# Wide dot products on VectorE, and a unit's up-rows scaled there by one broadcast multiply instead of 16 ScalarE activations

## What was changed

The 16 multiply-and-accumulate instructions of a unit's dots become two wide multiplies of 8 rows each, with the query broadcast over the rows, and two wide sums along the features. The 16 activations that scaled the up-rows on ScalarE are removed together with `unit_scale` and all its calls; instead VectorE does one multiply of 16 x 128 elements, with `vu` broadcast along the features, right after it has computed `vu`. A new semaphore orders the steps of the dots.

```diff
-            def unit_scale(t, u, rows):
-                act.wait_ge(u_v, t * UNITS + (u + 1))
-                for k in range(UR):
-                    up = ring[0:rows, u, k, D:ROW]
-                    ins = act.activation(up, up, ACT.Copy, scale=vu[0:rows, u, k:k + 1])
-                ins.then_inc(u_up, 1)
-
...
@@ -1205,19 +1186,31 @@
 
             def unit_dots(t, j, u, rows, latest=None):
                 r = slice(0, rows)
+                ch = Chain(dve, u_dve, t * UNITS + u, U_STEPS)
                 dve.wait_ge(gathered[u], t * (UR * 16) + UR * 16)
                 if latest is not None:
                     dve.wait_ge(t_qrep, latest + 1)
-                dve.sem_inc(carried)
-                for k in range(UR):
-                    w = ring[r, u, k, 0:D]
-                    ins = dve.tensor_tensor_reduce(w, w, qrep[r, j, :], 1.0, 0.0, ALU.mult, ALU.add, xu[r, k:k + 1])
-                ins.then_inc(u_arg, 1)
+                half = UR // 2
+                for i in range(2):
+                    w = ring[r, u, i * half:i * half + half, 0:D]
+                    ch.did(tt(w, w, qrep[r, j, :].unsqueeze(1).to_broadcast([rows, half, D]), ALU.mult))
+                for i in range(2):
+                    ch.wait(1)
+                    sums = dve.tensor_reduce(xu[r, i * half:i * half + half], ring[r, u, i * half:i * half + half, 0:D],
+                                             AX.X, ALU.add)
+                    if i == 0:
+                        ch.did(sums)
+                    else:
+                        sums.then_inc(u_arg, 1)
+                ch.end()
 
             def unit_share(t, j, u, rows):
                 r = slice(0, rows)
                 dve.wait_ge(u_th, t * UNITS + (u + 1))
                 tt(vu[r, u, :], th[r], smh[r, j, u * UR:u * UR + UR], ALU.mult).then_inc(u_v, 1)
+                dve.wait_ge(u_v, t * UNITS + (u + 1))
+                up = ring[r, u, :, D:ROW]
+                tt(up, up, vu[r, u, :].unsqueeze(2).to_broadcast([rows, UR, D]), ALU.mult).then_inc(u_up, 1)
 
             def end_tile(t, g, j, rows):
                 r = slice(0, rows)
```

More of the change, by code:

```diff
@@ L208, in tower @@
         gathered = [sem(f"gathered{u}") for u in range(UNITS)]
+        u_dve = sem("u_dve")
         u_arg = sem("u_arg")
@@ L948, in step @@
                     unit_gelu(t0, 0, 128)
-                    unit_scale(t0, 0, 128)
                 if moe:
@@ L961, in step @@
                 if cur == NB:
-                    unit_scale(t0, 1, 128)
                     t_soft(t0 + 1, 128)
@@ L970, in step @@
                     experts(s - 2, moe, 3, 4)
-                if cur == NB:
-                    unit_scale(t0, 2, 128)
                 if att:
@@ L993, in step @@
                     l_values(s - 1, att)
-                if cur == NB:
-                    unit_scale(t0, 3, 128)
                 if nxt:
@@ L1000, in step @@
                     unit_gelu(t0 + 1, 1, rows)
-                    unit_scale(t0 + 1, 0, rows)
                 if moe:
@@ L1010, in step @@
                 if cur:
-                    unit_scale(t0 + 1, 1, rows)
-                if cur:
                     unit_gelu(t0 + 1, 2, rows)
@@ L1018, in step @@
                     t_soft(t0 + 2, 128)
-                if cur:
-                    unit_scale(t0 + 1, 2, rows)
                 if att:
@@ L1028, in step @@
                     pool_soft(s - 1, att)
-                if cur:
-                    unit_scale(t0 + 1, 3, rows)
                 if att:
@@ L1038, in tower @@
         A_SHORT, L_SHORT = 14, 39
-        A_STEPS, T_STEPS, L_STEPS, R_STEPS = 18, 76, 55, 13
+        A_STEPS, T_STEPS, U_STEPS, L_STEPS, R_STEPS = 18, 76, 3, 55, 13
         @block.vector
```

## What the kernel has to compute

```python
w_down = w_down_embed[indices]
w_up = w_up_embed[indices]
x = jnp.einsum('nd,nhkd->nhk', q_tok, w_down)
x = jax.nn.gelu(x)
vals = x * jax.nn.softmax(best_s, axis=-1)
out = jnp.einsum('nhk,nhkd->nd', vals, w_up)
```

## Baseline

| | us |
|---|---|
| median of 3 runs (lowest, highest) | 3661.28 (3655.36, 3663.44) |
| the profiled execution, its own time | 3655.95 |
| its span in the profile | 3654.2 |
| GpSimd busy | 2630.3 (72%) |
| TensorE busy | 2689.2 (74%) |
| VectorE busy | 2134.1 (58%) |
| ScalarE busy | 1983.3 (54%) |

### Its profile

The page is one execution under the profiler, slowest core; times in us unless marked ns, Lnnn a source line. Parts: engine busy times, 40 slices in busy tenths (PEclk is TensorE's granted clock), DMA queues, the critical chain, the costliest instruction groups (busy, mean ns, idle before and its releaser), DMA issues.

```text
span 3654.2 us, 44743 instructions
## 1 busy us (share of the span) xinstructions
PE 2689.2 (74%) x10589; PEld 1691.4 (46%) x10631; DVE 2134.1 (58%) x13273; ACT 1983.3 (54%) x5053; POOL 2630.3 (72%) x2772
## 2 busy tenths in 40 slices
PE   4455768777787867678787777878777877878688
PEld 2132535444454545445454544545444554545366
DVE  4345665565666565566656556665655666665543
ACT  1334555555556565555656555565655655555554
POOL 3777777777777777777777777777777777777740
PEclk7567878887878887888888788788887878878788
DMA  2234343444444444343444434343444444343420
GB/s 98 81 107 109 107 109 106 109 111 108 110 107 109 107 109 111 108 111 107 109 107 110 110 109 110 107 110 107 111 108 111 110 107 109 107 111 107 108 66 4
DMA packets 155446, 380.09 MB, mean 104 GB/s; under 512 B 50602, under 2 KB 66860, under 8 KB 154924
## 3 DMA queue, kind: packets, MB, share of 16 engines
q0 software_dynamic: 135168, 358.12, 36.9%
q1 hardware_dynamic: 20012, 19.10, 1.6%
HBM read 368.62 MB, written 2.79 MB: 102 GB/s over the span
## 4 chain that ended last, share of the span: by engine, by line
POOL 66%; issue 22%; PE 7%; DVE 2%; ACT 2%; DMA 1%; SPq 0%; POOLq 0%; DVEq 0%; ACTq 0%
POOL ring L456 66%; PE bank_x L679 1%; PE bank_u L533 1%; PE bank_x L675 1%; ACT ring L860 1%; PE bank_l L617 1%; PE bank_l L609 1%; PE bank_s L524 1%; DVE ring L1214 1%; ACT ht L921 0%; DMA ring<-in_table_dram,idx 0%; PE bank_l L605 0%; PE bank_l L571 0%; DVE i L1149 0%; DVE s L1144 0%
## 5 line engine op out<-in xcount | busy, mean ns | idle before, releaser
L456 POOL DMA_INDIRECT ring<-in_table_dram,idx x2752 | 2627.9, 955 | 892.7 <-issue 890.5
L1214 DVE CUSTOM_DVE_ANT_0 ring<-ring,bank_q 128x128 f32<-128x128 f32 (+1 forms) x2752 | 587.6, 283 | 719.8 <-DMA ring<-in_table_dram,idx 715.3
L860 ACT ACTIVATE ring<-ring,vu 128x128 f32<-128x128 f32 (+1 forms) x2752 | 820.7, 388 | 80.5 <-DVE vu L1220 80.5
L533 PE MATMUL bank_u<-ring,ident 128*128 128x512 f32 (+1 forms) x1376 | 757.3, 702 | 103.9 <-ACT ring L860 103.9
L675 PE MATMUL bank_x<-z3t,w_s 128*128 128x255 f32 (+1 forms) x1408 | 442.1, 449 | 236.1 <-ACT ht L921 236.1
L921 ACT ACTIVATE ht<-bank_x,b_s 128x255 f32<-128x255 f32 (+1 forms) x704 | 289.0, 463 | 447.4 <-PE bank_x L675 445.5
L533 PEld LDWEIGHTS bank_u<-ring,ident 128*128 128x128 f32 (+1 forms) x1376 | 310.3, 231 | 454.6 <-issue 328.7
L675 PEld LDWEIGHTS bank_x<-z3t,w_s 128*128 128x128 f32 x1408 | 296.3, 223 | 342.1 <-ACT ht L921 259.4
L679 PE MATMUL bank_x<-ht,w_s 128*128 128x255 f32 (+1 forms) x1408 | 355.2, 398 | 23.5 <-ACT ht L921 23.5
L679 PEld LDWEIGHTS bank_x<-ht,w_s 128*128 128x128 f32 x1408 | 279.8, 204 | 78.5 <-ACT ht L921 38.0
L524 PE MATMUL bank_s<-ck,qt_s 128*128 128x512 f32 (+1 forms) x344 | 254.0, 830 | 22.6 <-ACT qt_s L809 13.6
(11 more groups left out here) (197 smaller groups left out, 3506.8 us busy)
## 6 DMA issues: line engine op xcount, KB each, us to landing
ring<-in_table_dram,idx POOLq DMA_INDIRECT x2752, 3.2
w_s<-in_w_dram SPq DMA_DIRECT2D x2, 2048.0 KB
x_s<-in_xg_dram SPq DMA_DIRECT2D x21, 191.2 KB, 4.3
out_dram<-acc SPq DMA_DIRECT2D x21, 127.5 KB
h1p<-h SPq DMA_DIRECT2D x43, 42.5 KB
h<-h2p SPq DMA_DIRECT2D x43, 42.5 KB
ring<-in_pq_w_dram SPq DMA_DIRECT2D x1, 512.0 KB, 3.5
ring<-in_pkeys_dram SPq DMA_DIRECT2D x1, 512.0 KB, 4.1
```

Of the source, the lines that this page charges most:

```text
L456: pool.indirect_dma_start(ring[0:rows, u, k, :], None, table, bass.IndirectOffsetOnAxis(ap=idx[0:rows, j, c:c + 1], axis=0)).then_inc(gath ...
L533: ins = mm(U[0:rows, :], ident[0:rows, 0:rows], ring[0:rows, u, 4 * c:4 * c + 4, D:ROW], start=(u == 0 and c == 0), stop=(u == UNITS - 1 a ...
L860: ins = act.activation(up, up, ACT.Copy, scale=vu[0:rows, u, k:k + 1])
L1214: ins = dve.tensor_tensor_reduce(w, w, qrep[r, j, :], 1.0, 0.0, ALU.mult, ALU.add, xu[r, k:k + 1])
```

## Forecast, written ahead of the run

The prediction took GpSimd's gathers to bound the kernel: 270 us of holds added to that engine, VectorE's new work absorbed by slack, and perhaps 5 us off the tail, gave 3925 us, range 3800 to 4030.

## Measured

The edit cost 7.0% of the run time.

The changed kernel takes 3920.55 us (median of 8 runs, 3908.59 to 3922.28) against 3662.36 us before (8 runs, 3655.36 to 3665.59): a ratio of 1.0699, with a 95% interval of 1.0685 to 1.0713. That is 258 us more.

What follows compares the result with a forecast made beforehand.

Steps and rivals of the forecast that it cites:

- GpSimd bounds the kernel: GpSimd's 2752 gathers of 0.955 us and the 890.5 us of idle time before them make 3518 of 3654 us.
- Taking 16 activations per unit off ScalarE gains little: ScalarE's 820.7 us of scaling, which the change removes, lies off GpSimd's path, so freeing ScalarE should gain little.
- One gather of 1.45 us beside one VectorE addition with two SBUF inputs means that such an instruction holds a gather to its end: Gather at 1809.84 lasts 1.45 us instead of 0.95; the extra 0.5 us ends about when the VectorE addition does.
- a coincidence: Strongest opposing case: the 0.5 us was chance, gathers are not held, about 3645 us; chance of faster 0.04.
- The wide products, which read the query from PSUM, hold nothing: The new wide dots on VectorE read one operand from PSUM like the old dots, so no disturbance of gathers expected.
- A hold of 1.6 us for each unit, 270 us in all: Gathers starting inside the new VectorE scaling are held 1.6 us on average; for 172 units, 270 us on GpSimd.
- The two bounds, 0.95 and 2.2 us: Least and greatest hold per scaling: gathers start every 1.25 us, and the scaling occupies some 2.2 us.
- VectorE's new work, 460 to 690 us, barely fits into 720 us of slack: Wide dots and scaling add 2.7 to 4 us per unit on VectorE, fitting its 720 us slack and longer period.
- A shorter ScalarE queue takes perhaps 5 us from the tail: At the kernel's end, less queued ScalarE work was to save perhaps 5 us.

## Afterwards

### Why the prediction was right

The main cause of the loss: the new scaling on VectorE reads both its inputs, the gathered rows and the factors `vu`, from SBUF, and a gather that GpSimd starts during such an instruction takes longer, as if it stood still until the instruction is all but done (2.16 to 2.23 us into its 2.29 us). GpSimd issues gathers one after the other for almost the whole run and sets the kernel's pace, so every hold is added to the time. Gathers held inside 169 of the 172 scalings lost 251.9 us in the trace, and the kernel became 258 us slower. With `vu` moved to PSUM, and all else of the change kept, the holds were 0.1 us and the kernel took 3653.74 us, 0.9986 times the time before.

- *GpSimd bounds the kernel.* Right. The gathers' busy time rose by 261.4 us and the span by 263.8 us, and GpSimd's idle time stayed (892.7 and 893.0 us).
- *Taking 16 activations per unit off ScalarE gains little.* Right. ScalarE's busy time fell from 1983.3 to 1191.1 us. With the change's loss taken away (`vu` in PSUM, the wide dots kept), what is left of the gain is 0.14%.
- *One gather of 1.45 us beside one VectorE addition with two SBUF inputs means that such an instruction holds a gather to its end.* Right, though argued from a single instance, which might have been a coincidence. The trace of the kernel before holds more of the kind: of 14 gathers that were held inside one of these 0.69 us additions, 13 were let go 0.55 to 0.57 us after its start. In the kernel after, 168 gathers were let go 2.16 to 2.23 us after the start of the scaling that covered their start. The Trainium skill states the like in "SBUF — State Buffer", section "Who interferes with whom": a VectorE instruction with two SBUF inputs contends with a GpSimd instruction that reads SBUF. The run with `vu` in PSUM agrees (mean gather 953 ns, against 1050). Which of a gather's accesses is held, the reading of its indices `idx` or another, no run here shows.
- *The wide products, which read the query from PSUM, hold nothing.* Right. With the wide dots alone the kernel took 1.0017 times the time before, and the gathers averaged 958 ns.
- *A hold of 1.6 us for each unit, 270 us in all.* Nearly: 1.49 us for each scaling. The two bounds, 0.95 and 2.2 us, were sound (a gather always starts inside 2.2 us when gathers start every 1.25 us; the measured holds ran from 0.94 to 2.06 us). The mean lies a little below their middle and depends on where the scalings fall among the gathers: with the narrow dots kept, the same scaling held gathers for only 1.36 us each, and the kernel took 3903.33 us.
- *VectorE's new work, 460 to 690 us, barely fits into 720 us of slack.* The size was right (busy time rose by 579 us), the "barely" somewhat too cautious. With `vu` in PSUM VectorE was 75% busy, still waited 427.8 us for gathered rows, and GpSimd kept its pace (892.4 us idle). So only 292 us of the 719.8 us were used; the rest came out of other waits. Its waits for ScalarE's exponentials, for instance, fell from 86.0 to 32.5 us. The margin did shrink: of the chain of work that ended last, the gathers make 46% of the span there and VectorE 13%, against 66% and 2% before.
- *A shorter ScalarE queue takes perhaps 5 us from the tail.* Wrong, but small. From the end of the last gather to the end of the run it was 3654.22 - 3523.92 = 130.3 us before and 3917.95 - 3785.63 = 132.3 us after.

### What to carry to other kernels

When GpSimd issues indirect DMAs all the time, look at the longest of them in the trace, not at their median, and at what VectorE ran when they started: one such pair pointed to the 258 us here, and the runs showed that it was no coincidence. A wide VectorE instruction with two tensor inputs should then read one of them from PSUM if it can: here moving the 64 factors per token there took away the whole loss. Where it can't, cutting it into pieces caps the hold at one piece; four pieces took the loss from 7.0% to 0.8%, and what is left should depend on how the pieces' pitch meets that of the gathers (one pitch alone was run).

### What the runs showed of the hardware that was not expected

Whichever starts first makes the other wait, but the two don't lose alike. A gather that was already under way when the scaling began took its usual time (105 cases, mean 0.947 us, longest 1.01). Where it had begun more than 0.03 us earlier, the scaling lost nothing either (2.29 us). But in 23 of the 169 scalings a gather started almost together with the scaling, from 0.02 us before it to 0.04 us after it. Those gathers took their usual 0.94 to 0.95 us, and it was the scaling that became longer, 2.30 to 2.36 us; no other scaling took over 2.294. One such case in the kernel after:

```profile
2865.78 2.36 DVE L1213 TENSOR_TENSOR ring<-ring,vu 128x2048 f32<-128x2048 f32 x1
2865.82 0.94 POOL L457 DMA_INDIRECT ring<-in_table_dram,idx  x1 [0.30 <-issue]
...
2867.06 1.90 POOL L457 DMA_INDIRECT ring<-in_table_dram,idx  x1 [0.30 <-issue]
```

With `vu` in PSUM 19 gathers started as close to a scaling, and none of the scalings grew. Minimum, median and maximum of the scaling in ns, with both inputs in SBUF and with one in PSUM:

```profile
L1213 DVE TENSOR_TENSOR ring<-ring,vu x172: 2286/2292/2360, 88.6 to 3795.0; 128x2048 f32<-128x2048 f32 x168, 85x2048 f32<-85x2048 f32 x4
```

```profile
L1213 DVE TENSOR_TENSOR ring<-ring,bank_q x172: 2282/2287/2289, 87.9 to 3527.4; 128x2048 f32<-128x2048 f32 x168, 85x2048 f32<-85x2048 f32 x4
```

The Trainium skill, in "SBUF — State Buffer", section "Summary: rules for kernel authors", has the second of the two to issue blocked until the first finishes. These traces agree on who waits, and for a gather that comes second nearly on how long. For a scaling that comes second they don't: it lost at most 0.07 us to a gather that takes 0.95 us. So in these traces a gather stands in VectorE's way only briefly, near its own start, while a scaling stands in a gather's way for some 2.2 us.

The rhythm matters as well as the length. The gathers start every 1.25 us and each hold shifts the rhythm, so the positions of later starts depend on earlier holds. The same scaling cost 243 us with the narrow dots put back and 258 us with the wide ones. Cut into four instructions, both inputs still in SBUF, it cost 31 us, where starts at random moments would have cost an estimated 85.
